# A graph layer and a mixture of experts on one core: experts' pipeline one slot deeper, groups of seven tiles, the first group's scatters spread

### Which function is being tuned?

```python
def gnn(x, dst, src):                  # x is the layernorm of the (6250, 256) input; the first 6250 edges count
    xt = (x @ weight).reshape(n, 4, 64)
    alpha = softmax(leaky_relu((xt[row] * attn_l).sum(-1) + (xt[col] * attn_r).sum(-1)), axis=1)
    tmp = einsum('nh,nhd->nd', alpha[:n], xt[col[:n]])      # a gather of rows of xt
    return broadcast_to(tmp[:, None, :], (n, 4, 64)).reshape(n, 256)

def ffn(x):                            # 8 experts, 256 -> 512 -> 256, two of them count for each row
    probs = softmax(x @ gate_w + gate_b)
    top2_vals, top2_idx = top_k(probs, 2)
    for each expert e:
        out += cw[:, e:e+1] * (gelu(x @ W1[e] + b1[e]) @ W2[e] + b2[e])

x = x + gnn(layernorm(x))
return x + ffn(layernorm(x))
```

### What does the change do?

- The experts' pipeline runs over virtual slots `V`, one per tile, with four empty ones after the first seven tiles. A tile is transposed in slot v-2, has its first product in v-1, gelu in v, its second transposition in v+1 and its second product in v+3 (before: v+2 by the old count, with transposition and first product in one slot). `xThi`, `xTlo`, `hThi` and `hTlo` are doubled, and `xin` has four buffers.
- There are seven groups of seven tiles in place of ten of 7, 4 and 3. Five groups, not six, release expert tiles of their own (`FULL`); the last two release the rest together, from expert tile 63 on.
- A group's work is cut into a front half (attention, residual, x2) and a back half (layernorm's end, gate, ranks), with buffers of their own, and a group's front runs while the one before is still in its back half. A new group begins every 11 slots.
- The 14 scatters of the first group are issued two tiles at a time (one at last) behind chunks 8 to 11 of the table, and no longer all behind chunk 6.
- ScalarE issues the stores of x2 and the loads of x; the first `xin` loads stand ahead of the last waits for the table. The combining starts at `V[complete - 1] + 8` in place of `complete + 5`, at the same pace; `complete` of the first 35 tiles is 77, where it was 71 for the first 32.

```diff
-XR = 3
+XR = 4
...
-SIZES = (7, 4, 3, 7, 7, 4, 3, 7, 4, 3)
-FULL = (0, 1, 2, 3, 4, 5)
-SECOND = (((0, 0), (3, 7), (0, 15)), ((0, 0), (1, 0), (0, 8)), 2, 2, 1)
-THIRD = (((0, 13), (4, 4), (1, 3)), ((0, 1), (3, 0), (3, 0)), 2, 2, 2)
-SEVEN = (((2, 1), (0, 3), (3, 3), (2, 0), (0, 2), (3, 3), (0, 2), (1, 0)),
...
-PLAN = {1: (3, SECOND), 2: (5, THIRD), 3: (8, SEVEN), 4: (15, SEVEN), 5: (22, FOUR), 6: (28, THREE), 7: (34, SEVEN),
-        8: (41, FOUR), 9: (47, THREE)}
-BEHIND = 5
+SIZES = (7, 7, 7, 7, 7, 7, 7)
+FULL = (0, 1, 2, 3, 4)
+EARLY_BIAS = 50
+
+BUBBLES = {1: 4}
...
+BASES = {3: 12, 4: 23, 5: 34, 6: 45}
+FRONT = ((0, 1, 1), (1, 1, 1), (3, 1, 1), (4, 2, 1), (5, 1, 1), (6, 2, 1))
+BACK = ((9, 1, 1), (10, 2, 1), (11, 1, 0), (13, 2, 1), (14, 1, 0), (17, 1, 0))
+EXPS = ((2, 0, 1),)
+SQUARES = ((7, 2, 2), (8, 2, 1))
+NORMS = ((10, 2, 2), (11, 2, 1))
+RANKS, ONE_HOT = 12, 16
+LAST_EXP, WEIGHTS = 16, 18
+STARVED = 8
+FIRST_FRONT = {1: ((6, 0, 4), (7, 0, 10)), 2: ()}
+FIRST_BACK = {1: (), 2: ((10, 1, 1), (11, 2, 1), (12, 1, 0), (14, 2, 1), (15, 1, 0), (18, 1, 0))}
+FIRST_EXPS = {1: ((6, 0, 1),), 2: ((8, 0, 1),)}
+FIRST_SQUARES = {1: ((7, 0, 7),), 2: ((9, 0, 4), (10, 2, 1))}
+FIRST_NORMS = {1: ((8, 0, 7),), 2: ((11, 2, 2), (12, 2, 1))}
+FIRST_RANKS = {1: (8, 9), 2: (13, 17)}
+BEHIND = 8
 PACE = 0.72
 
...
+    V = []
+    for q in range(TILES):
+        V.append(V[-1] + 1 + (BUBBLES.get(level(q), 0) if level(q) > level(q - 1) else 0) if V else 0)
+    AT_X, AT_F, AT_G, AT_H, AT_S, AT_STORE = ({} for _ in range(6))
+    for q, v in enumerate(V):
+        second = min(v + 3, V[-1] + 2)
+        AT_X[v - 2], AT_F[v - 1], AT_G[v], AT_H[v + 1] = q, q, q, q
+        AT_S.setdefault(second, []).append(q)
+        AT_STORE.setdefault(second + 1, []).append(q)
...
+    SCATTERED = {8: (0, 2), 9: (2, 4), 10: (4, 6), 11: (6, 7)}
...
-        hThi = sb("hThi", [P, HID], F32R)
-        hTlo = sb("hTlo", [P, HID], F32R)
+        hThi = sb("hThi", [P, 2, HID], F32R)
+        xThi = sb("xThi", [P, 2, KC * P], F32R)
+        xTlo = sb("xTlo", [P, 2, KC * P], F32R)
+        xin = sb("xin", [P, XR, D])
+        hTlo = sb("hTlo", [P, 2, HID], F32R)
         hb = sb("hb", [P, 2, HID])
+        squares = sb("squares", [P, D])
...
-            COMB.append(max(complete(k) + BEHIND, COMB[-1] + PACE if COMB else 0))
+            COMB.append(max(V[complete(k) - 1] + BEHIND, COMB[-1] + PACE if COMB else 0))
+        END = max(V[-1] + 5, int(COMB[-1]) + 2)
...
+        def planned(s, where, first, steady):
+
+            before, after = [], []
+            for g in range(1, GROUPS):
+                for at, b, a in first[g] if g in first else ((BASES[g] + o, b, a) for o, b, a in steady):
+                    if at == s:
+                        before.append((g, b))
+                        after.append((g, a))
+            return (before, after)[where]
...
+            sp.wait_ge(a_turn, PLACE[(SEVENS - 1) * GT - 1, 2] + 1)
+            sp.wait_ge(a_own, (SEVENS - 1) * GT)
+            for q in range(XR):
+                load_tile(q)
+            sp.wait_ge(s_dummies, 16)
+            load_x(sp, 1)
...
-                if c == 6:
-                    scatters(0)
+                if c in SCATTERED:
+                    scatters(0, *SCATTERED[c])
...
-                    act.wait_ge(s_wlo, 2 * E)
-                act.activation(xThi[:, :], bank[0][:, 0:D], ACT.Copy).then_inc(p_xhi, 1)
+                    act.wait_ge(a_own, NT)
+                act.activation(xThi[:, j % 2, :], bank[0][:, 0:D], ACT.Copy).then_inc(p_xhi, 1)
-                if j:
-                    act.wait_ge(p_y, j)
-                act.activation(hThi[:, :], bank[3 + j % 2][:, :], ACT.Copy).then_inc(p_hhi, 1)
+                if j >= 2:
+                    act.wait_ge(p_y, j - 1)
...
+            for s in range(-2, V[-1] + 5):
+                if s in AT_G:
+                    gelu(AT_G[s])
+                if s in AT_X:
+                    x_high(AT_X[s])
+                parts(s, 0)
+                if s in AT_H:
+                    h_high(AT_H[s])
+                for j in AT_S.get(s, ()):
+                    if j < EARLY_BIAS:
+                        y_out(j)
+                for j in AT_STORE.get(s, ()):
+                    store_tile(j)
+                parts(s, 1)
+                if s == BASES[LAST] + LAST_EXP:
+                    act.wait_ge(s_em, 1)
+                    act.activation(em[:, :, :], em[:, :, :], ACT.Exp).then_inc(s_gexp, 1)
 
...
+            def parts(s, where):
+
+                if s == STARVED:
+                    if where:
+                        run(back_of[1], 6)
+                        run(front_of[2], 4)
+                        run(back_of[1], 4)
+                        run(front_of[2], 5)
+                        run(back_of[1], 1)
+                        run(front_of[2], 5)
+                    return
+                for g, count in planned(s, where, FIRST_BACK, BACK):
+                    run(back_of[g], count)
+                for g, count in planned(s, where, FIRST_FRONT, FRONT):
+                    run(front_of[g], count)
+
...
+            for s in range(-2, END):
+                if s in AT_X:
+                    x_low(AT_X[s])
+                parts(s, 0)
+                for j in AT_S.get(s, ()):
+                    if j >= EARLY_BIAS:
+                        add_bias2(j)
+                if s in AT_H:
+                    h_low(AT_H[s])
+                parts(s, 1)
+                if s == BASES[LAST] + WEIGHTS:
+                    run(back_of[LAST], 1)
+                while combined < NT and COMB[combined] <= s:
                     combine(combined)
...
+            for s in range(-2, V[-1] + 4):
+                for j in AT_S.get(s, ()):
+                    second_product(j, places.pop(j))
+                for g in range(1, GROUPS):
+                    if s == ranks_slot(g)[0]:
                         ranks(g)
-                    if j == at + plan[3] and at > 5 and (g in FULL or g == LAST):
+                    if s == ranks_slot(g)[1] and (g in FULL or g == LAST):
                         turn_one_hot(g)
-                if 1 <= j <= TILES:
-                    turn_h(j - 1)
-                if j + 1 < TILES:
-                    first_product(j + 1, places[j + 1])
-                for g, (at, plan) in PLAN.items():
-                    if j == at + plan[2] and at <= 5:
-                        ranks(g)
-                        turn_one_hot(g)
+                if s in AT_X:
+                    turn_x(AT_X[s])
+                if s in AT_H:
+                    turn_h(AT_H[s])
+                if s in AT_F:
+                    places[AT_F[s]] = place(AT_F[s])
+                    first_product(AT_F[s], places[AT_F[s]])
```

More of the change, by code:

```diff
@@ L325, in gnn_moe, with ranks_slot, load_x @@
         for k in range(NT):
-            COMB.append(max(complete(k) + BEHIND, COMB[-1] + PACE if COMB else 0))
[L327 to L336, removed]
+            COMB.append(max(V[complete(k) - 1] + BEHIND, COMB[-1] + PACE if COMB else 0))
[8 more added lines that the diff above has]
+            return (before, after)[where]
+        def ranks_slot(g):
+            return FIRST_RANKS[g] if g in FIRST_RANKS else (BASES[g] + RANKS, BASES[g] + ONE_HOT)
+        def load_x(engine, g):
+            if g:
+                engine.wait_ge(s_x2, g)
+            for seven, t0, t1, i in pieces_of(g):
+                engine.dma_start(xr[:, OWN[g] + i:OWN[g] + i + t1 - t0, :], seven_rows(x, seven)[:, t0:t1, :]
+                                 ).then_inc(s_xin[g % 2], 16)
         @block.sync
@@ L445, in store_out @@
                 sp.dma_start(tile_rows(out, k), xr[:, k % CR, :]).then_inc(c_st[k % CR], 16)
-            def group_rows(j):
-                for g, (at, plan) in PLAN.items():
[L449 to L452, removed]
-            reloaded = stored = 0
[L455 to L466, removed]
+            sp.wait_ge(a_turn, PLACE[(SEVENS - 1) * GT - 1, 2] + 1)
[4 more added lines that the diff above has]
+            load_x(sp, 1)
+            sp.wait_ge(a_out, len(ITEMS))
+            for i in range(CHUNKS):
+                sp.wait_ge(a_store[i], 16 * len(range(i, 2 * SEVENS, CHUNKS)))
+            sp.dma_start(b2bc[:, :], b2.rearrange("e m -> (e m)").partition_broadcast(P)).then_inc(s_b2, 16)
+            loaded = XR
+            reloaded = stored = 0
+            for s in range(END):
+                while loaded < TILES and V[loaded] <= s + 4:
+                    if level(loaded) == NF and level(loaded - 1) < NF:
                         pads()
[L468 to L471, removed]
+                    load_tile(loaded)
+                    loaded += 1
+                if reloaded == 0 and COMB[0] <= s + 4:
                     for k in range(CR - 2):
@@ L474, in _ @@
                     reloaded = CR - 2
-                while stored < NT and COMB[stored] + 1 < j:
+                while stored < NT and COMB[stored] + 1 < s:
```

(104 more changed lines are left out.)

115 lines of the change are left out of this document (47 added, 68 removed).

### What did one profiled run look like?

The page is one execution under the profiler, slowest core; times in us unless marked ns, Lnnn a source line. Parts: engine busy times, 40 slices in busy tenths (PEclk is TensorE's granted clock), DMA queues, the critical chain, the costliest instruction groups (busy, mean ns, idle before and its releaser), DMA issues.

```text
span 695.6 us, 13590 instructions
## 1 busy us (share of the span) xinstructions
PE 537.6 (77%) x3177; PEld 453.4 (65%) x3177; DVE 383.9 (55%) x1380; ACT 312.8 (45%) x684; POOL 306.9 (44%) x352
## 2 busy tenths in 40 slices
PE   5878783777337878777788787878999999999950
PEld 4655462556226666666677576767998998998950
DVE  2784750114756567565656565566333357676672
ACT  2575651424324654645445664444444444444410
POOL 5500143060177717365566256403000177777763
PEclk9799986859559999999999998999999999999995
DMA  8909756451144733534353435324222468889884
GB/s 269 341 31 346 237 168 198 149 143 41 41 150 158 207 141 133 176 120 153 113 189 111 149 123 173 106 68 151 77 63 77 121 194 257 272 267 276 262 239 123
DMA packets 85353, 114.98 MB, mean 165 GB/s; under 512 B 13028, under 2 KB 72876, under 8 KB 85152
## 3 DMA queue, kind: packets, MB, share of 16 engines
q1 hardware_dynamic: 56720, 65.99, 30.0%
q0 software_dynamic: 13440, 34.36, 16.1%
q10 hardware_dynamic: 15120, 13.77, 5.8%
HBM read 64.69 MB, written 49.47 MB: 164 GB/s over the span
## 4 chain that ended last, share of the span: by engine, by line
PE 44%; DVE 22%; ACT 10%; issue 10%; DMA 6%; POOL 3%; ACTq 3%; SPq 1%; DVEq 0%; POOLq 0%
PE bank L1220 6%; PE bank L1328 5%; PE bank L1334 5%; PE bank L1329 4%; PE bank L1317 4%; PE bank L1303 4%; PE bank L1304 4%; PE bank L1308 4%; PE bank L1182 4%; DVE hTlo L1134 3%; ACT bank L663 3%; ACT hThi L731 2%; POOL dispatched_rows L582 2%; PE bank L1305 2%; DMA xr<-x,edge 2%
## 5 line engine op out<-in xcount | busy, mean ns | idle before, releaser
L582 POOL DMA_INDIRECT dispatched_rows<-gx,posi x98 | 97.9, 999 | 161.2 <-DVE posi L1059 92.2
L596 POOL DMA_INDIRECT gx<-expert_rows,posi x98 | 99.5, 1015 | 107.7 <-DMA expert_rows<-yb 78.5
L1328 PE MATMUL bank<-w2hi,hThi 128*128 x420 | 119.4, 314 | 31.7 <-ACT hThi L731 29.1
L1329 PE MATMUL bank<-w2lo,hThi 128*128 x420 | 110.9, 291 | 0.0
L1134 DVE TENSOR_TENSOR hTlo<-bank,hThi 128x512 fp32r<-128x512 f32 x105 | 72.0, 686 | 68.2 <-ACT hThi L731 68.1
L1328 PEld LDWEIGHTS bank<-w2hi,hThi 128*128 128x128 f32 x420 | 82.6, 197 | 38.5 <-issue 38.0
L1303 PE MATMUL bank<-w1hi,xThi 128*128 x210 | 95.6, 455 | 14.8 <-ACT xThi L713 14.4
L1220 PE MATMUL bank<-wcat,turned 128*128 128x309 f32 (+2 forms) x252 | 81.1, 447 | 16.3 <-ACT turned L634 16.3
L713 ACT ACTIVATE xThi<-bank 128x256 fp32r<-128x256 f32 x105 | 40.2, 383 | 109.6 <-PE bank L1182 108.3
L719 ACT ACTIVATE hb<-bank 128x512 f32<-128x512 f32 x105 | 62.7, 597 | 57.8 <-issue 54.3
L1304 PE MATMUL bank<-w1lo,xThi 128*128 x210 | 86.2, 410 | 0.0
(11 more groups left out here) (184 smaller groups left out, 890.1 us busy)
## 6 DMA issues: line engine op xcount, KB each, us to landing
xin<-dispatched_rows SPq DMA_DIRECT2D x105, 128.0 KB
expert_rows<-yb ACTq DMA_DIRECT2D x105, 128.0 KB
xa<-x SPq DMA_DIRECT2D x7, 896.0 KB, 9.0
xr<-gnn_rows SPq DMA_DIRECT2D x49, 128.0 KB
out<-xr SPq DMA_DIRECT2D x49, 128.0 KB
transformed_rows<-xt SPq DMA_DIRECT2D x7, 604.0 KB, 5.0
w1lo<-w SPq DMA_DIRECT2D x8, 512.0 KB, 10.2
w2lo<-w SPq DMA_DIRECT2D x8, 512.0 KB, 10.9
```

The lines of the kernel that those rows point to most:

```text
L582: pool.indirect_dma_start(xs, bass.IndirectOffsetOnAxis(posi[:, k, i:i + 1], 0), gx[:, SLOT[k], 0:D], None, bounds_check=XS_ROWS - 1, oob_ ...
L596: pool.indirect_dma_start(gx[:, c + i * GT, 0:D].bitcast(I32), None, ys, bass.IndirectOffsetOnAxis(posi[:, k, i:i + 1], 0), bounds_check=X ...
L1328: pe.matmul(o, lhs, weights(w2hi, at, c * D, D), start=c == 0, stop=False)
L1329: pe.matmul(o, lhs, weights(w2lo, at, c * D, D), start=False, stop=False)
```

### How fast was the old version?

| | before |
|---|---|
| median of 3 runs | 697.6 us (694.3 to 700.28) |
| the profiled execution: time, span | 697.36 us, 695.6 us |
| mean granted TensorE clock | 0.905 |
| TensorE matmul busy | 537.6 us, 77% |
| VectorE, ScalarE, GpSimd busy | 383.9, 312.8, 306.9 us |

### Did it help?

The kernel now needs 7.0% less time.

The changed kernel takes 648.6 us, the median of 4 runs (645.5 to 651.2), against 696.9 us for the kernel before (now the median of 4 runs): a ratio of 0.930, with a 95% interval of 0.924 to 0.936. The profiled executions span 643.8 and 695.6 us.

What follows compares the result with a forecast made beforehand. The prediction took the engine-to-engine chain within a slot to bound the kernel's middle. Start 206 + middle 219 + dense part 175 + tail 45 = 645 us, 7.5% faster, range 622 to 672 us.

Steps and rivals of the forecast that it cites:

- tile 7 at 206 us: Start of the kernel: expert tile 7 comes at 206 us, about where it was before the change.
- 51 slots at 4.3 us in the middle: Slots while groups are worked: TensorE's floor 3.9 us, VectorE's need 3.6 us a slot, 4.3 us taken, 219 us in all.
- What bounds the middle: From 250 to 500 us: the chain from engine to engine within a slot bounds the kernel, at 5.5 us a tile.
- The start: First group's scatters on GpSimd: spreading them brings the table about 6 us earlier, against six more scatters at 1.3 us.
- The tail: End of the kernel: the combining's 98 gathers, 1.34 us each, start nearer the experts' end; tail grows from 26 to about 45 us.
- The dense part: Behind the middle, experts run dense: 47 tiles and slots at 3.73 us, 175 us.
- The rival: VectorE's interleaved halves hold up every slot: middle 280 us, tile 7 at 220 us, total 720 us; slower by over 1%: 0.04.

### Why was the prediction right: the total held, in part by luck, and the middle's cause was missed?

The forecast was 645 us with a range of 622 to 672, made of tile 7 at 206 us, 51 slots at 4.3 us in the middle, 47 at 3.73 us and a tail of 45 us. It is a sum of moments in a trace, so the profiled span of 643.8 us is what it should be held against.

**The sum held, in part by luck.** Tile 7's low half of x was made at 204.0 us. From there to TensorE's last product, at 594.9 us, were 390.9 us, where 394 were forecast. Two errors cancel in this. The 51 slots behind tile 7 took 208.3 us, 4.08 each and not 4.3, some 11 us less than forecast. And the last tile's x was halved at 582.6 us, but its second product ended only at 594.9: these 12.3 us, in which the pipeline drains, stand in no term of the sum. The tail was 48.9 us (643.8 - 594.9), where 45 were forecast. Before, TensorE ended at 672.8 us and 22.8 us lay behind it.

**What bounds the middle: the step that missed.** The forecast put it on the chain from engine to engine within a slot and meant the deeper pipeline by it; the even spread of VectorE's work it did not price at all. The main cause of the measured gain is that VectorE's work on the groups no longer stands in long runs in front of the experts' steps: the middle, tiles 7 to 63, went from 305.3 to 226.1 us. Between two of the experts' steps VectorE had 12 stretches of group work of over 3 us in that middle, and it has none now. The runs make a ladder for the 79.2 us:

| | tiles 7 to 63, us | step |
|---|---|---|
| kernel before | 305.3 | |
| seven groups alone in it | 281.9 | -23.4 |
| changed kernel with the old pipeline and VectorE's pieces bunched (691.8 us) | 274.5 | -7.4 |
| the same with the pieces spread (659.6 us) | 239.0 | -35.5 |
| with the deeper pipeline and double halves (the changed kernel, 648.6 us) | 226.1 | -12.9 |

Spreading is the largest step. The size of the last two depends on which is taken first: with the deep pipeline there already, spreading brings 24.4 us (250.5 to 226.1; the kernel 669.1 to 648.6 us), and depth on bunched pieces brings 24.0 (274.5 to 250.5). They are two cures of one illness: a bunch delays a half by up to a slot, and either the bunch is broken up or the half is wanted a slot later. Where the pieces of groups 3 and later are spread, depth brings nothing (117.2 us for tiles 21 to 49 with the old pipeline, 118.4 with the deep one); 10.6 of its 12.9 us lie between tiles 7 and 21, where groups 1 and 2 are worked by a plan of their own.

The steps are not exact prices. The bunches of the third row are heavier than those of the kernel before: 19 stretches of over 3 us, where seven groups alone had 9. So the 7.4 us above it are what several other things brought (the overlap, the front buffers, ScalarE issuing the stores of x2) less what the heavier bunches cost, and the 35.5 us below it hold that cost too. Their sum does not depend on the bunches: from seven groups alone to the spread pieces with the old pipeline the middle became 42.9 us shorter. Two rivals for these can be ruled out as the main part. The amount of VectorE's work is one: it was busy for 147.3 us of the middle with bunched pieces and 144.2 with spread ones, though the middles are 35.5 us apart; and from seven groups alone to bunched pieces it fell by 14.2 us (161.5 to 147.3), and the middle by 7.4 only. The overlap of neighbouring groups is the other: with a group begun every 14 slots in place of 11, tiles 21 to 49 took 117.2 us, and 118.4 in the changed kernel.

The Trainium skill, "Perfetto Trace Analysis", section "Optimizing Scalar/DVE Operations", advises for an engine that isn't full but makes others idle: "breaking up instructions may allow work to be completed sooner". The traces agree in kind, though what was broken up here is a run of instructions and not one of them: VectorE was busy for 153 of 250 us in the middle before, and spreading its pieces, which moved work among slots and took none away, was worth 20.5 us of the kernel's time.

**The start: a size that missed.** Spreading the first group's scatters was taken for 6 us at the table; it gave 20.8 (the first gather at 120.3 instead of 141.0 us). For 17.8 us GpSimd's 14 scatters had held up the copies that the table's stores wait for. ScalarE then stood for a buffer that such a store had to free, and TensorE for ScalarE. Before, between 85 and 130 us:

```profile
ACT xt L647 <- DMA transformed_rows<-xt: 12.6, 1, 12.6
PE bank L1220 <- ACT turned L634: 11.4, 1, 11.4
```

Tile 7 still came at the forecast time, by luck, since the other side was mis-sized by as much. Group 1 needs seven tiles gathered and scattered, with its front put behind six slots of experts. From its first gather to its first scatter it took 59.4 us (47.2 before), and from there to tile 7 24.3 us (15.7 before): together 20.8 us more. The forecast had the second part, six more scatters at 1.3 us, and left out the 12.2 us of the first. With the scatters put back alone, tile 7 came at 222.6 us and the kernel took 665.5 us. So the spread scatters, worth 17 us, pay for most of what the larger second group costs.

**The tail: right, mechanism and size.** The 98 gathers of the combining can't begin before expert tile 76 is stored, at 504.5 us, and run for 128.8 us (131.3 before), almost without a break. Before, they began when tile 70 was stored, and the experts had longer to go. With one gather for each tile in place of two (the other expert's row left out) the span was 624.1 instead of 643.8 us in the one run of it, with the experts as they were (tile 104 at 582.9 and 582.6 us). About 1.3 us from one gather to the next is GpSimd's time alone, 1.0 of it the instruction: the landing took 2.8 to 4.7 us and went on beside it. The Trainium skill, "Perfetto Trace Analysis", section "DMA Instruction — SWDGE (GPSIMD)", says that such a row ends when the last descriptor is generated, not when the data has moved; the rows agree.

**The dense part.** 3.73 us a tile were taken and 3.72 measured (152.5 us for 41 tiles).

**The rival.** That VectorE's two halves would hold up every slot as before (5.5 us a tile, 720 us) did not happen. With a group begun every 14 slots, so that neighbours' halves hardly overlapped, the 28 tiles from 21 to 49 took 117.2 us; with the overlap, 118.4.

### What carries over to other kernels?

An engine that is half busy can still be the one that everything waits for, if its side work stands in long runs between the short steps that feed the bottleneck. Look at the longest run between two such steps, not at the busy share, and first break up the runs; a deeper pipeline helps against the same delays, and adds less once they are gone (24.0 us of the middle with bunches, 12.9 without). When the order of steps in a slot is made for one depth, an experiment on the depth has to change the order too: with depth and halves alone put back the kernel took 690.1 us, with the old order as well 659.6 us. Coarser groups save fixed work in the middle but pay at both ends: on their own, seven groups for ten made the kernel 13 us slower. And a sum of slots needs a term for the pipeline's last tile: here 12.3 us lay between its entry and TensorE's end.

### What did the runs show of the hardware that had not been expected?

While TensorE waits for group 1, its granted clock falls. The windows of the changed kernel (the clock is the number before the last two):

```profile
140.00:203.00 63.00, 15.20 (x110) 13.81 (x109) 33.58 (x144) 14.47 (x36) 29.52 (x31) 0.62 0.29 90
203.00:212.00 9.00, 6.81 (x17) 4.21 (x17) 1.57 (x7) 5.90 (x18) 6.87 (x8) 0.50 0.94 299
```

In the first stretch it was busy for 15.2 of 63 us; in the 9 us behind it, with work again, it was granted 0.50, its 1.2 GHz level. The first two steps behind tile 7 took 5.0 and 4.8 us, though the pipeline was only filling and TensorE had less to do in them than in a full slot of 3.8 us. Of the first product of a tile, the first and the last row at that level, and the same two rows two slots later, when the clock was granted in full (1.00 from 213.8 to 217 us):

```profile
205.40 0.79 PE L1365 MATMUL bank<-w1hi,xThi 128*128 x1 [0.21 <-issue]
...
207.69 1.06 PE L1370 MATMUL bank<-w1hi,xTlo 128*128 x2
...
215.29 0.49 PE L1365 MATMUL bank<-w1hi,xThi 128*128 x1
...
216.55 0.62 PE L1370 MATMUL bank<-w1hi,xTlo 128*128 x2
```

The product took 3.35 us, and 3.32 us in the next slot, against 1.88 us at the full clock: 2.9 us more in two slots. So a hole costs more than its own length.
